# Quantised feed-forward: its weights prepared, and the row maxima of its input measured, inside the attention stage before it

**Trace summary.** How to read it: one execution, slowest core, us unless ns; L and a number is a source line. 1 busy time by engine, 2 the same in 40 slices (tenths; PEclk the granted TensorE clock), 3 DMA queues, 4 the chain that set the end, 5 groups by cost and what they waited for, 6 DMA issues and landing times. The chain is left out here.

```text
span 2010.3 us, 33273 instructions
## 1 busy us (share of the span) xinstructions
PE 1772.8 (88%) x12380; PEld 1468.2 (73%) x12380; DVE 1167.0 (58%) x2378; ACT 935.6 (47%) x1748; POOL 451.6 (22%) x731
## 2 busy tenths in 40 slices
PE   2699999985999999758867969979999999999997
PEld 1577777765788887625547969967888888888886
DVE  2466667743676767468865868954254353443533
ACT  1267777651555555555545746654132331332311
POOL 3533344101111110024433855510000000000000
PEclk9699999985999999969987989989999999999999
DMA  5765566606776777090000013340000000000000
GB/s 168 160 142 128 126 135 136 129 5 158 175 164 154 169 158 155 5 311 11 0 0 1 2 61 114 119 157 15 1 32 32 1 32 11 22 32 1 21 11 22
DMA packets 106877, 164.61 MB, mean 82 GB/s; under 512 B 13376, under 2 KB 85056, under 8 KB 102720
## 3 DMA queue, kind: packets, MB, share of 16 engines
q1 hardware_dynamic: 101600, 158.34, 31.1%
q10 hardware_dynamic: 5120, 4.20, 1.2%
HBM read 115.83 MB, written 54.00 MB: 84 GB/s over the span
## 5 line engine op out<-in xcount | busy, mean ns | idle before, releaser
L2143 ACT ACTIVATE ffn_hidden_slots<-ps,ffn_sh 128x512 f32<-128x512 f32 x128 | 88.1, 688 | 424.2 <-PE ps L2029 424.2
L2029 PE MATMUL ps<-ffn_uT_hi,h 128*128 128x512 f32 x512 | 200.2, 391 | 2.3 <-DVE ffn_uT_lo L2186 2.3
L2029 PE MATMUL ps<-ffn_gT_hi,ffn_h 128*128 128x512 f32 x512 | 199.7, 390 | 2.0 <-DVE ffn_gT_lo L2199 2.0
L2029 PE MATMUL ps<-ffn_gT_lo,ffn_h 128*128 128x512 f32 x512 | 199.8, 390 | 0.0
L2029 PE MATMUL ps<-ffn_uT_lo,h 128*128 128x512 f32 x512 | 199.6, 390 | 0.0
L609 ACT ACTIVATE cross_probs<-ps 128x512 f32<-128x512 f32 x192 | 115.4, 602 | 108.2 <-PE ps L419 70.3
L609 ACT ACTIVATE latent_probs<-ps 128x512 f32<-128x512 f32 x192 | 115.4, 602 | 99.2 <-PE ps L419 56.1
L824 DVE TENSOR_REDUCE latent_neg_max<-ps 128x2 f32<-128x512 f32 (+1 forms) x192 | 129.8, 682 | 40.4 <-PE ps L398 28.6
L148 POOL TENSOR_TENSOR shifted<-moments,eps 128x4 f32<-128x4 f32 x8 | 1.6, 202 | 659.5 <-DVE moments L2219 659.5
L2197 DVE CAST ffn_hT_hi<-ffn_hidden_slots 128x512 fp32r<-128x512 f32 x64 | 27.3, 427 | 195.4 <-ACT ffn_hidden_slots L2143 195.4
L824 DVE TENSOR_REDUCE cross_neg_max<-ps 128x2 f32<-128x512 f32 (+1 forms) x192 | 129.2, 682 | 9.0 <-PE ps L398 8.5
(11 more groups left out here) (431 smaller groups left out, 5318.7 us busy)
## 6 DMA issues: line engine op xcount, KB each, us to landing
latent_split<-latent_qk_hi SPq DMA_DIRECT2D x16, 512.0 KB, 3.0
latent_split<-latent_qk_lo SPq DMA_DIRECT2D x16, 512.0 KB, 4.2
queries<-latent_split SPq DMA_DIRECT2D x32, 256.0 KB, 4.9
keys<-latent_split SPq DMA_DIRECT2D x32, 256.0 KB, 6.2
cross_split<-cross_qk_hi SPq DMA_DIRECT2D x16, 512.0 KB, 3.1
cross_split<-cross_qk_lo SPq DMA_DIRECT2D x16, 512.0 KB, 4.1
queries<-cross_split SPq DMA_DIRECT2D x32, 256.0 KB, 4.9
keys<-cross_split SPq DMA_DIRECT2D x32, 256.0 KB, 6.5
```

Of the source, the lines that this page charges most:

```text
L2029: last = nc.tensor.matmul(out_ap, a, b, start=start and n == 0, stop=stop and n == 1, **kw)
L2143: nc.scalar.activation(hidden_slots[:, n % 2], ps[:, HIDDEN_BANK + o % 4, :], ACT.Gelu, scale=scales[:, o:o + 1]).then_inc(activated, 1)
```

**Timings so far.**

- median of 3 runs: 2010.58 us (2000.95 to 2011.05)
- span of the profiled execution: 2010.3 us
- TensorE busy in the span: 1772.8 us (88%)
- VectorE busy: 1167.0 us (58%)
- ScalarE busy: 935.6 us (47%)
- GpSimd busy: 451.6 us (22%)
- last VectorE work of the cross attention: 851.5 us
- first instruction of the feed-forward stage: 855.3 us
- first gate product of the feed-forward stage: 876.2 us

**Computes.**

```python
def _weight_quant(w):                      # w_gate, w_up: 1024 x 256, w_down: 256 x 1024
    scale = 1.0 / jnp.clip(jnp.mean(jnp.abs(w)), 1e-05)
    wq = jnp.clip(jnp.round(w * scale), -1.0, 1.0) / scale
    return w + jax.lax.stop_gradient(wq - w)

def _act_quant(x):
    scale = 127.0 / jnp.clip(jnp.max(jnp.abs(x), axis=-1, keepdims=True), 1e-05)
    xq = jnp.clip(jnp.round(x * scale), -128.0, 127.0) / scale
    return x + jax.lax.stop_gradient(xq - x)

def _bitlinear(x, w):
    return jnp.einsum('bsi,oi->bso', _act_quant(x), _weight_quant(w))

gate = jax.nn.silu(_bitlinear(x, w_gate))
up = _bitlinear(x, w_up)
return _bitlinear(gate * up, w_down)
...
x = _layernorm(x + _L0_xattn_ref(x, ctx_1024, ctx_1024, ...), axis=-1)
x = _layernorm(x + _L0_ffn_ref(x, L0_ffn_w_gate, L0_ffn_w_up, L0_ffn_w_down), axis=-1)
```

**Modification.** The weight matrices are fetched in the cross attention; in its slots 1, 5 and 9 ScalarE sums one matrix's absolute values, SyncE sends the 128 row sums through DRAM and broadcasts them back in the two slots that follow, and in the slot after that VectorE forms the scale and GpSimd rounds and clips the matrix. VectorE measures the row maxima of one sequence in each slot from 3 on; only sequence 15 is left for the feed-forward stage. In the feed-forward loop the measuring is gone, and GpSimd forms `out_scale` in place of VectorE. The rounded weights have their own SBUF space on the right side (12 KB of each partition), and the scratch space for dynamic transfers is set to 1024.

```diff
+def measure_rows(nc, core, dve, i):
+
+    nc.vector.tensor_reduce(core.x_max[:, i], core.X[:, i, :].rearrange("p (t d) -> p t d", d=D), AX.X, ALU.max, apply_absolute_value=True)
+    dve.drain()
+    nc.vector.tensor_scalar(core.x_scale[:, i], core.x_max[:, i], 1e-5, 1.0 / 127.0, ALU.max, ALU.mult)
+    dve.drain()
+    return nc.vector.reciprocal(core.x_inv[:, i], core.x_scale[:, i])
...
+        def matrix_at(s, start):
+
+            m, late = divmod(s - start, 4)
+            return m if not first and late == 0 and 0 <= m < 3 else None
...
+                def load_matrix(m):
+                    if m >= 2:
+                        sp.wait_ge(quant_signs, m - 1)
+                    sp.dma_start(quant_raw[:, m % 2].rearrange("p a n -> p (a n)"), core.quant_source[m].rearrange("p c n -> p (c n)")).then_inc(quant_in[m % 2], 16)
+
+                def send_sums(m):
+                    sp.wait_ge(quant_summed, 2 * m + 2)
+                    sp.dma_start(summed_by_row[m], quant_sums[:, m]).then_inc(sums_out, 16)
+
+                def fetch_sums(m):
+                    sp.wait_ge(sums_out, 16 * m + 16)
+                    sp.dma_start(quant_total[:, m, :], summed_by_row[m].rearrange("p a -> (p a)").partition_broadcast(P)).then_inc(total_in, 16)
...
+                load_matrix(0)
+                load_matrix(1)
...
+                    for start, step in ((2, send_sums), (3, fetch_sums)):
+                        if matrix_at(s, start) is not None:
+                            step(matrix_at(s, start))
+                    if s == 5:
+                        load_matrix(2)
...
+                def sum_matrix(m):
+                    act.wait_ge(quant_in[m % 2], 16 * (m // 2) + 16)
+                    for u in range(2):
+                        nc.scalar.activation(core.quant_flat[m][:, u * INNER:(u + 1) * INNER], quant_raw[:, m % 2, u], ACT.Abs, accum_out=quant_sums[:, m, u:u + 1]).then_inc(quant_summed, 1)
...
+                    if matrix_at(s, 1) is not None:
+                        sum_matrix(matrix_at(s, 1))
...
+                def signs_of(m):
+                    pool.wait_ge(quant_scaled, m + 1)
+                    for u in range(2):
+                        half = quant_raw[:, m % 2, u]
+                        nc.gpsimd.tensor_scalar(half, half, core.quant_inv[:, m:m + 1], ROUND, ALU.mult, ALU.add)
+                        pool.drain()
+                        nc.gpsimd.tensor_scalar(half, half, ROUND + 1.0, ROUND - 1.0, ALU.min, ALU.max)
+                        pool.drain()
+                        last = nc.gpsimd.tensor_scalar(core.quant_flat[m][:, u * INNER:(u + 1) * INNER], half, -ROUND, 1.0, ALU.add, ALU.mult)
+                    last.then_inc(quant_signs, 1)
...
+                    if matrix_at(s, 4) is not None:
+                        signs_of(matrix_at(s, 4))
...
+                def scale_of_matrix(m):
+                    dve.wait_ge(total_in, 16 * m + 16)
+                    nc.vector.tensor_reduce(quant_mean[:, m:m + 1], quant_total[:, m, :], AX.X, ALU.add)
+                    dve.drain()
+                    nc.vector.tensor_scalar(core.quant_scale[:, m:m + 1], quant_mean[:, m:m + 1], 1.0 / (D * INNER), 1e-5, ALU.mult, ALU.max)
+                    dve.drain()
+                    nc.vector.reciprocal(core.quant_inv[:, m:m + 1], core.quant_scale[:, m:m + 1]).then_inc(quant_scaled, 1)
+
+                def measure_state(i):
+                    dve.wait_ge(normalized, i + 1)
+                    measure_rows(nc, core, dve, i)
...
+                    if not first and live(s - 3):
+                        measure_state(s - 3)
+                    if matrix_at(s, 4) is not None:
+                        scale_of_matrix(matrix_at(s, 4))
...
-                pe.wait_ge(ones_ready, 1)
-                pe.wait_ge(summed, 6)
-                nc.tensor.matmul(ps[:, Y_BANK, 0:6], ones[:], sums[:], start=True, stop=True).then_inc(total_ready, 1)
                 pe.wait_ge(xT_ready, 1)
+                gate_and_up(0, 0, 0, None)
                 turn_state(1)
-                pe.wait_ge(signs_ready, 4)
-                gate_and_up(0, 0, 0, None)
                 gate_and_up(1, 0, 1, 1)
-                pe.wait_ge(signs_ready, 6)
...
                 integers_of_state(0, 0)
-                for u in range(6):
-                    act.wait_ge(raw_in[u], 16)
-                    nc.scalar.activation(flat[u // 2][:, (u % 2) * INNER:(u % 2 + 1) * INNER], raw[:, u, :], ACT.Abs, accum_out=sums[:, u:u + 1]).then_inc(summed, 1)
+                gate_tile(0, 0, 0, 0)
                 integers_of_state(1, 1)
-                for u in range(6):
-                    act.wait_ge(clipped, u + 1)
-                    nc.scalar.activation(flat[u // 2][:, (u % 2) * INNER:(u % 2 + 1) * INNER], raw[:, u, :], ACT.Copy, bias=-ROUND).then_inc(signs_ready, 1)
-                    if u >= 4:
-                        gate_tile(u - 4, 0, u - 4, 0)
+                gate_tile(1, 0, 1, 0)
...
                 def round_state(i, e, free):
-                    pool.wait_ge(x_measured, i + 1)
+                    if i == B - 1:
+                        pool.wait_ge(x_measured, 1)
                     if free is not None:
                         pool.wait_ge(x_turned, free)
                     for t in range(TT):
-                        last = nc.gpsimd.tensor_scalar(x_round[:, t, :], tile_of(core, i, t), x_inv[:, e, t:t + 1], ROUND, ALU.mult, ALU.add)
+                        last = nc.gpsimd.tensor_scalar(x_round[:, t, :], tile_of(core, i, t), core.x_inv[:, i, t:t + 1], ROUND, ALU.mult, ALU.add)
...
+                    if n >= 2:
+                        pool.wait_ge(row_added, n)
+                    nc.gpsimd.tensor_scalar(out_scale[:, t:t + 1], h_scale[:, t:t + 1], w_scale[:, 2:3], None, ALU.mult).then_inc(out_scaled, 1)
...
                 round_state(0, 0, None)
+                scale_inputs(0, 0)
                 round_state(1, 1, 1)
-                pool.wait_ge(scale_ready, 1)
-                scale_inputs(0, 0)
                 scale_inputs(1, 1)
...
-                def measure_state(i, e):
-
-                    nc.vector.tensor_reduce(x_max[:, e], core.X[:, i, :].rearrange("p (t d) -> p t d", d=D), AX.X, ALU.max, apply_absolute_value=True)
-                    dve.drain()
-                    nc.vector.tensor_scalar(x_scale[:, e], x_max[:, e], 1e-5, 1.0 / 127.0, ALU.max, ALU.mult)
-                    dve.drain()
-                    nc.vector.reciprocal(x_inv[:, e], x_scale[:, e]).then_inc(x_measured, 1)
...
-                    nc.vector.tensor_scalar(out_scale[:, one], h_scale[:, one], w_scale[:, 2:3], None, ALU.mult)
 
                 def add_row(n, i, e, t):
                     dve.wait_ge(down_raw, n + 1)
+                    dve.wait_ge(out_scaled, n + 1)
...
-                nc.vector.memset(ones[:], 1.0).then_inc(ones_ready, 1)
-                measure_state(0, 0)
-                measure_state(1, 1)
-                dve.wait_ge(total_ready, 1)
-                nc.vector.tensor_reduce(w_sum[:], ps[:, Y_BANK, 0:6].rearrange("p (n a) -> p n a", a=2), AX.X, ALU.add).then_inc(row_added, 1)
-                dve.drain()
-                nc.vector.tensor_scalar(w_scale[:], w_sum[:], 1.0 / (D * INNER), 1e-5, ALU.mult, ALU.max)
-                dve.drain()
-                nc.vector.reciprocal(inv_scale[:], w_scale[:]).then_inc(scale_ready, 1)
-                dve.drain()
-                for u in range(6):
-                    nc.vector.tensor_scalar(raw[:, u], raw[:, u], inv_scale[:, u // 2:u // 2 + 1], ROUND, ALU.mult, ALU.add)
-                    dve.drain()
-                    nc.vector.tensor_scalar(raw[:, u], raw[:, u], ROUND - 1.0, ROUND + 1.0, ALU.max, ALU.min).then_inc(clipped, 1)
+                nc.vector.memset(first_row[:], 0.0).then_inc(row_added, 1)
+                measure_rows(nc, core, dve, B - 1).then_inc(x_measured, 1)
                 dve.wait_ge(in_scaled, 1)
                 for n in range(TILES):
                     i, t = divmod(n, TT)
-                    if t == 1 and i + 2 < B:
+                    if t == 0:
                         dve.wait_ge(in_scaled, i + 1)
-                        measure_state(i + 2, i % 2)
                     hidden_product(n, i % 2, t)
...
-    nc = bacc.Bacc("TRN2", target_bir_lowering=False, num_devices=1)
+    nc = bacc.Bacc("TRN2", target_bir_lowering=False, num_devices=1, dynamic_dma_scratch_size=1024)
```

More of the change, by code:

```diff
@@ L273, in piped_attention @@
         raw_piece, rounded = sb("raw_piece", [P, 2, PIECE]), sb("rounded", [P, PIECE], F32R)
+        if not first:
+            quant_raw, quant_sums, quant_total = sb("quant_raw", [P, 2, 2, INNER]), sb("quant_sums", [P, 3, 2]), sb("quant_total", [P, 3, 2 * P])
+            quant_mean = sb("quant_mean", [P, 3])
+            summed_by_row = nc.dram_tensor("quant_row_sums", [3, P, 2], F32, kind="Internal").ap()
+            quant_in = [sem(f"quant_in{n}") for n in range(2)]
```

(35 more changed lines are left out.)

1 line of the change is left out of this document (removed).

**Effect.** The edit hardly moved the run time (+0.18%).

The changed kernel took 2009.15 us (median of 20 runs, 2006.89 to 2012.84) against 2006.08 us for the kernel before (median of 20 runs, 2000.13 to 2011.05). The ratio is 1.0018, with a 95% interval of 1.001 to 1.0026: 3 us slower, where 13 us less was forecast.

A forecast was written before the change was run, and what follows sets the result against it. The prediction took weight preparation to bound the feed-forward entry, and a cycle over VectorE, GpSimd, TensorE and ScalarE its loop. It summed 2010.6 - 18.0 - 1 + 6 = 1997.6 us and predicted 1997.5 us, range 1989 to 2007.

The forecast's parts named there:

- preparation of the weights off the path: Feed-forward entry: first gate product at about 858.2 instead of 876.21 us, 18.0 us saved, all on the path.
- the loop: Feed-forward loop: taking the measuring and output scale away only widens VectorE's idle time; 1 us gain counted.
- stalls in the cross attention: Cross attention: pauses in VectorE's maxima or ScalarE's exponentials can reach TensorE; 6 us counted, including 2 MB more of transfers.
- the stored row maxima: Feed-forward entry: with row maxima already stored, rounding starts about 1.3 us earlier, part of the 18.0 us.
- the cycle that sets a pair's time: Feed-forward loop: VectorE's product and maximum, GpSimd's rounding, TensorE (idle 2.05 us), ScalarE; the 1.46 us measuring is outside it.
- the two-bank ring: Cross attention: PSUM rings two banks deep, so a 1.46 us pause in VectorE's maxima can reach TensorE.
- VectorE's average load: Cross attention: VectorE busy 13.38 of 20 us, so the averages leave room for some 22 us of added work.
- GpSimd mostly idle: Cross attention: GpSimd, busy 3.08 of 20 us, takes the added rounding of the weights.
- The ScalarE sums and the added transfers: Cross attention: six sums of about 1.06 us on ScalarE, and 2 MB more of transfers at the stage's start.
- The start: Time of the kernel before, from which the forecast subtracts and adds its terms: 2010.6 us.

**Why the prediction was wrong.**

The forecast was 1997.5 us, from 2010.6 - 18.0 (preparation of the weights off the path) - 1 (the loop) + 6 (stalls in the cross attention). The changed kernel took 2009.15 us against 2006.08 before.

**The step that failed: the sum had no term for the stages behind the change.** Main cause of the outcome: the five new small tiles, 448 bytes of SBUF in each partition, moved all tiles on the left side against the weights of the final feed-forward on the right side. In that untouched stage TensorE has no pause, and its matmuls with weights right and moving data left then started 0.234 instead of 0.228 us apart. The stage grew by 11.7 us in the profiles, of which 9.4 are its eight rounds (each on two sequences), of 82.46 instead of 81.29 us. This is shown from both sides: 64 bytes left empty behind the new tiles, which restores the old offsets, took the changed kernel from 2009.15 to 1997.49 us; 448 bytes left empty in the kernel before, and nothing else, took it from 2006.08 to 2019.14 us.

**The gain at the entry was right, and a little larger.** The first gate product of the feed-forward was forecast 18.0 us earlier and came 18.0 us earlier (6.61 instead of 24.59 us behind the last row statistics of the cross attention). Of these, the prediction gave 1.3 us to the stored row maxima; 0.9 to 1.3 are borne out, as with the maxima measured in the feed-forward again the product came 7.95 us behind, and 6.61 to 7.02 in the kernels that store them. The stretch from the last row statistics of the cross attention to the first of the feed-forward gained 21.0 us, as TensorE was back at the full granted clock 4.4 us behind its first gate product instead of some 12. The prediction had no term for these 3 us.

**The loop was right in its mechanism; its 1 us is too small to be told.** The prediction said that measuring the row maxima is not in the cycle that sets a pair's time, and counted 1 us. The loop went from 152.84 to 151.65 us, while four profiles with the loop of the kernel before lie between 150.58 and 152.84. VectorE's wait for the Silu grew from 1.58 to 3.25 us and the pair became no shorter. With the measuring put back, the way from the cross attention to the loop's end was 0.7, 1.4 and 4.0 us longer in three kernels, where fifteen times 1.46 us on the path would have made some 20. With the output scale given back to VectorE as well the loop took 150.28 us against 149.50, inside its own variation.

**The stalls in the cross attention were mis-sized: 6 us forecast, 12.0 measured.** The mechanism was in the main as told, a pause in VectorE's maxima that reaches TensorE through the two-bank ring. The prediction took VectorE's average load for room (13.38 of 20 us) and did not ask where in a slot (the work of one sequence) the added work goes. It stands behind a wait of 1.39 us for ScalarE and ahead of a maximum that TensorE waits for. The measuring costs 0.7 us there in every slot, some 8 us in all: with the measuring back in the loop the stretch fell by 7.9 us. Put into that wait of 1.39 us, the same work cost nothing (slots of 22.11 us against 22.13 before). The other 4 us come from the three slots in which a matrix is rounded, two of them 1.5 us longer than a plain slot and the third 1.9. The 1.5 us are 0.8 for the matrix's scale, which VectorE computes at that same place, and 0.7 for a cause that the prediction did not have, as it called GpSimd mostly idle. VectorE's instruction that splits the second half of the maxima took 0.94 us instead of 0.17 beside GpSimd's rounding, and TensorE waited 0.68 us more. With scale and measuring moved, the rounding came earlier and met the split of the first half: its two instructions took 0.74 and 1.02 us, and TensorE waited 1.76 us instead of 0.34. With the rounding held back until they are done these slots fell from 23.73 to 22.63 us. The ScalarE sums and the added transfers, which the 6 us were also to cover, show no cost: with VectorE's work moved, the slots with the sums took 22.11 us, and the stretch from the end of the first attention into the cross attention took 97.30 us after and 99.77 before.

**The start.** The forecast counted from 2010.6 us, the median of three runs; over 20 runs it is 2006.08. Those 4.5 us put the forecast too high, so the step from before to after was missed by more than the two times suggest (-13 forecast, +3.1 measured). That the changed kernel with 64 bytes left empty takes 1997.49 us, almost the time forecast, is luck: 6 us more stalls stand against 3 us more gain at the entry and the 4.5 us of the start.

**What would have been faster than both.** The changed kernel with 64 bytes left empty, the measuring and the scale placed in VectorE's waits, and GpSimd's rounding held back took 1990.52 us (ratio to before 0.9918, 0.9903 to 0.9933). With 64 bytes left empty and the measuring simply left in the loop it took 1988.95 us (0.9925, 0.9912 to 0.9938). The two cannot be told apart.

What stays open: why an offset between the two operands' places costs TensorE time. The runs show that it does, and for which of the four offsets tried. Also open is what, beside the wait of 2.0 to 2.5 us, decides whether a pair of tiles in the loop falls to the half clock.

**What to carry to other kernels.**

When a change adds or removes tiles, compare the addresses of all stages, also of those that it does not touch, and keep the weights and the moving data of a stage without pauses at the same offset modulo 256 bytes; a few small tiles here cost 11.7 us, where the new entry to the feed-forward had won 21. Work moved into a busy stage is priced by its place and not by the engine's average load: put it directly ahead of an instruction that waits for another engine anyway, never between such a wait and something that TensorE waits for. An idle GpSimd is not free either, where VectorE has short SBUF-to-SBUF instructions on the path; moving a step on VectorE also moves the GpSimd work that waits for it.

**What the runs showed of the hardware.**

- Matmuls of 128x128 weights and 128x512 moving data (float32 passed as fp32r) started 0.228 us apart when weights and moving data began at the same offset modulo 256 bytes, and 0.234 us apart at offsets of 448 bytes; a round of the final feed-forward took 81.27 us at offsets 0 and 256, 82.3 us at 128 and 82.46 us at 448. Moving both operands' tiles to 448 bytes past a multiple of 512 cost nothing (81.27 us). At the same offset the steady distance was 0.227 us, with the first five matmuls behind a down product at 0.228 to 0.236; at an offset of 448 all lay at 0.232 to 0.236.
- The Trainium skill, in SBUF — State Buffer, section "SBUF: two separate sides", says that TensorE never waits on another user of SBUF. No run here shows TensorE waiting on another engine's access, but its matmuls became 2.5 to 3% slower by the placement of tiles alone: contention between engines is not all that placement in SBUF can cost.
- VectorE instructions on 16 elements for each partition, SBUF to SBUF, took 0.74 to 1.02 us instead of 0.17 beside GpSimd instructions of 1.04 to 1.12 us, and ended with them; maxima read from PSUM kept their 0.68 us.
- A wait of TensorE of 2.37 us in the loop was followed by a stretch at the half clock (1.2 GHz level) and made a pair of tiles 11.28 instead of 9.73 us. Waits of 2.05 and 2.06 us were followed by it in one pair and not in another, so the length of the wait alone does not decide. Two kernels with the same instructions in the loop took 149.5 and 152.9 us for it, with three and five pairs above 11 us.
